# A graph network's second edge loop: VectorE's four-tile comparisons split into one instruction per tile

## The chip, the cores and the metric

The kernel runs on one core of one Trainium2 chip. The metric is the device time of one execution in microseconds. The core's engines run side by side: TensorE (PE), VectorE (DVE), ScalarE (ACT), GpSimd (POOL) and SyncE (SP), each with its own instruction stream; they wait for each other through semaphores.

## The reference: what is computed

Two graph layers run over 6250 nodes with 256 features and 106250 edges (`src`, `dst`). In short:

```
# layer 0: messages of the source rows, weighted by edge attributes, summed by target
x = layernorm(x + sum_by_dst(message0(x[src], attr)) )
# layer 1: batch norm h, then a sum by target and a sum by source
a_in  = segment_sum((h @ W_in  + b_in )[src] * iw, dst)
a_out = segment_sum((h @ W_out + b_out)[dst] * ow, src)
xi = concat(a_in, a_out) @ W_x2i + b_x2i ;  hh = h @ W_h2h
h  = new_gate + input_gate * (h - new_gate)      # sigmoid and tanh of the halves of xi + hh
x  = layernorm(x + h)
```

The linear maps are applied after the sums, so the edge loops only move and add rows of 257 words (256 features and a one).

## The kernel before, in words

**Tiles and blocks.** Nodes form 49 blocks of 128. Edges, sorted by target, form 928 tiles of 128; two tiles (a pair) belong to one block. A sum by node is a matmul: a 128x128 one-hot matrix, "edge row p belongs to local node e", times the 128 edge rows. The one-hot comes from a comparison on DVE: each edge's local node number (`SLOC`, one number a partition and tile) against `iota_row`, the row 0..127. Four tiles (`U = 4`) are a group, four groups (`R = 4`) a round; there are 58 rounds.

**Before the edited stretch.** The first edge loop (layer 0, L1160 on DVE) makes its one-hots at L1171, one instruction a tile, and its products at L1181, one a tile. The next stretch (the `out_round` loops) writes, for every edge, the weighted target row to `edge_rows` in device memory, ordered by source.

**The last edge loop ("loop over x1").** It has two sides.
- *Target side* (`in_group`), a group g: POOL gathers four tiles of rows of x1 by source with indirect DMAs (L521) into `rows_buf`, as soon as DVE has put the indices (L1137, `in_index`, a round ahead) and PE has finished the group four before. DVE compares (L1414) into `onehot[g % 2]`. ScalarE scales these by the edge weights (L675) into `onehot_w`. PE multiplies (L909). DVE adds the two pair sums, which are two groups old, into `acc` (L1404).
- *Source side* (`out_sums`), a group g: SyncE loads four tiles of `edge_rows` into a ring of three (`out_ring`, L383), when PE has finished the group g-3. DVE compares the local source number that lies in each row's last word (L1429) into `hot_out[g % 2]` (which the trace calls wbig; `out_ring` it calls msg). PE multiplies (L919), and DVE adds (L1409).

In 38 rounds both sides run: PE and DVE each go through in 0, out 0, out 1, in 1, out 2, in 2, out 3, out 4, in 3, out 5, in this order. A mixed round finishes the source side. In the 17 rounds after it the node blocks' source parts are made between the target groups (PE L928 to L938, DVE `part_made` L1438 to L1443, ScalarE L681 and L686). The last 2 rounds have the target side alone. At the head of each round DVE reads the round's block numbers into registers (L1133, L1397).

The waits that matter here: PE starts `in_group` g when ScalarE's scaled one-hots are there, the gathers have landed and DVE's adds of that group are done (L904 to L906). It starts `out_group` g when the comparison, the load and the adds of that group are done. DVE does `out_sums` g only when PE has finished source group g-2, so that `hot_out`'s buffer is free, and the load has landed (L1426, L1427). ScalarE waits for `s_flags1`, which the comparison raises (L671):

```python
def weigh(i, r):
    act.wait_ge(s_flags1, R * i + r + 1)
    act.wait_ge(k["sums"], R * i + r + R - 1)
    for u in range(U):
        w = srt[:, bass.ds(UT * i + U * r + u, 1), WIN]
        ins = nc.scalar.activation(onehot_w[:, r % 2, u, :], onehot[:, r % 2, u, :], ACT.Copy, scale=w)
    ins.then_inc(k["scaled"], 1)
```

## Time and profile before

| | |
|---|---|
| time, median of 3 runs | 4361.5 us (4358.7 to 4365.75) |
| the profiled execution's own time | 4360.9 us |
| its span, first to last instruction | 4359.2 us |
| mean granted TensorE clock | 0.913 of full speed |
| first edge loop, some | 240 to 1460 us |
| `out_round` loops, some | 1612 to 2800 us |
| both sides together, 38 rounds, some | 2834 to 3650 us |
| target side with node parts, some | 3690 to 4084 us |

A profile gives one execution. Its views put the instructions of a line together (how many, how long they kept the engine busy, mean length of one, idle time of the engine in front of them and what ended it), list them in order of time, or add them up by stretches of the span. "Issue" as the end of an idle time means that the profile shows nothing that was waited for. In a group of overlapping instructions the busy time is the time covered, and less than count times length.

### The profile page before, as it was taken

Reading aid. Unit: us, or ns where it says so; the run is one execution under the profiler, and the core shown is the slowest. Engines: PE = TensorE matmul, PEld = TensorE weight load, DVE = VectorE, ACT = ScalarE, POOL = GpSimd, SP = SyncE. Lnnn points to the kernel's source line nnn. Section 1 sums busy time; section 2 is a strip of 40 time slices with the busy share of each in tenths; the row PEclk is TensorE's granted clock in tenths of the full one; section 3 lists DMA queues with packets and bytes.
Section 4 is the critical chain, followed back from the end, with each engine's and each line's share of the span. In section 5 each row is a group of like instructions: output and inputs, shape, how many; then the busy total and the mean of one; then the engine's idle time right before and its main releaser. Section 6 shows DMA issues by size and latency. Waiting matters only on the chain.

```text
span 4359.2 us, 73316 instructions
## 1 busy us (share of the span) xinstructions
PE 3263.3 (75%) x12521; PEld 2386.3 (55%) x12522; DVE 2900.2 (67%) x7383; ACT 1777.7 (41%) x5411; POOL 2971.3 (68%) x3056
## 2 busy tenths in 40 slices
PE   8857777777776787566666666588888888888788
PEld 3345555555555675455554455377777776455432
DVE  7578888888887564555555555466666665454468
ACT  7266666666666223333333333322222222232233
POOL 6567777777777227777777777777777777666611
PEclk9989999999999899878878888799999999898789
DMA  2045554333336772222222222377878877555754
GB/s 87 24 112 110 110 110 106 103 103 103 102 103 92 175 231 103 102 103 102 103 102 103 102 103 103 114 235 243 248 242 243 248 243 209 152 156 156 123 158 153
DMA packets 385094, 612.64 MB, mean 141 GB/s; under 512 B 180498, under 2 KB 206844, under 8 KB 384796
## 3 DMA queue, kind: packets, MB, share of 16 engines
q0 software_dynamic: 133632, 366.51, 29.8%
q1 hardware_dynamic: 251420, 245.67, 18.7%
q8 instruction: 14, 0.23, 0.0%
q14 instruction: 28, 0.23, 0.0%
HBM read 419.54 MB, written 192.40 MB: 140 GB/s over the span
## 4 chain that ended last, share of the span: by engine, by line
PE 26%; issue 21%; POOL 17%; DMA 15%; DVE 12%; ACT 4%; DVEq 3%; ACTq 1%; POOLq 1%; SPq 0%
POOL rows_buf L521 13%; DMA edge_rows<-rows_buf,idx_out 8%; PE ps L909 5%; PE ps L938 4%; PE ps L849 4%; PE ps L919 4%; DMA msg<-edge_rows 3%; POOL msg L472 2%; DMA rows_buf<-x_rows,idx_stage 2%; PE ps L809 2%; DMA rows_buf<-in_x,idx_stage 2%; PE ps L834 2%; ACT rows_buf L645 2%; DVE msg L1298 1%; POOL edge_rows L555 1%
## 5 line engine op out<-in xcount | busy, mean ns | idle before, releaser
L521 POOL DMA_INDIRECT rows_buf<-x_rows,idx_stage x928 | 957.7, 1032 | 368.1 <-issue 219.7
L521 POOL DMA_INDIRECT rows_buf<-in_x,idx_stage x928 | 907.3, 978 | 324.1 <-issue 275.2
L555 POOL DMA_INDIRECT edge_rows<-rows_buf,idx_out x928 | 914.3, 985 | 301.8 <-issue 200.6
L784 PE MATMUL ps<-rows_buf,onehot_w 128*128 128x256 f32 x1856 | 584.0, 397 | 364.6 <-DVE acc L1150 249.1
L645 ACT ACTIVATE rows_buf<-ps,srt 128x257 f32<-128x257 f32 x928 | 399.1, 476 | 794.9 <-PE ps L849 534.0
L614 ACT ACTIVATE msg<-rows_buf,srt 128x64 f32<-128x64 f32 x2088 | 523.8, 334 | 411.3 <-DMA rows_buf<-in_x,idx_stage 408.1
L909 PE MATMUL ps<-rows_buf,onehot_w 128*128 128x257 f32 x1856 | 504.4, 419 | 218.1 <-ACT onehot_w L675 165.3
L784 PEld LDWEIGHTS ps<-rows_buf,onehot_w 128*128 128x128 f32 x1856 | 339.3, 193 | 494.4 <-DVE acc L1150 312.9
L675 ACT ACTIVATE onehot_w<-onehot,srt 128x128 f32<-128x128 f32 x928 | 296.5, 390 | 758.1 <-DVE onehot L1414 737.6
L849 PE MATMUL ps<-acc,onehot 128*128 x1856 | 576.9, 467 | 3.2 <-ACT rows_buf L645 3.1
L786 PE MATMUL ps<-msg,onehot 128*128 128x256 f32 x1856 | 559.1, 383 | 0.0
L909 PEld LDWEIGHTS ps<-rows_buf,onehot_w 128*128 128x128 f32 x1856 | 373.4, 208 | 321.2 <-DVE acc L1404 180.9
L834 PE MATMUL ps<-ident,loc_stage 128*128 128x128 f32 x928 | 180.4, 328 | 405.0 <-DVE loc_stage L1289 404.6
L849 PEld LDWEIGHTS ps<-acc,onehot 128*128 128x128 f32 x1856 | 426.1, 241 | 73.9 <-issue 4.0
L919 PE MATMUL ps<-msg,wbig 128*128 128x257 f32 x1856 | 441.4, 387 | 3.3 <-DVE acc L1409 3.1
L919 PEld LDWEIGHTS ps<-msg,wbig 128*128 128x128 f32 x1856 | 359.6, 194 | 62.9 <-DVE acc L1409 8.2
L834 PEld LDWEIGHTS ps<-ident,loc_stage 128*128 128x128 f32 x928 | 118.1, 160 | 501.6 <-DVE loc_stage L1289 493.1
L786 PEld LDWEIGHTS ps<-msg,onehot 128*128 128x128 f32 x1856 | 357.6, 193 | 50.8
L1327 DVE COPY rows_buf<-srt 128x4 f32 (+1 forms) x232 | 40.6, 175 | 434.6 <-DMA edge_rows<-rows_buf,idx_out 434.6
L1150 DVE TENSOR_TENSOR acc<-acc,ps 128x512 f32 x468 | 317.7, 679 | 6.6 <-PE ps L786 6.2
L619 ACT ACTIVATE onehot_w<-onehot,srt 128x128 f32<-128x128 f32 x928 | 292.8, 386 | 6.7 <-DVE onehot L1171 6.7
L1181 DVE TENSOR_TENSOR prod<-rows_buf,srt 128x192 f32<-128x192 f32 x928 | 271.4, 355 | 5.6
(244 smaller groups left out, 4345.0 us busy)
## 6 DMA issues: line engine op xcount, KB each, us to landing
msg<-edge_rows SPq DMA_DIRECT2D x232, 516.0 KB, 4.9
edge_rows<-prod SPq DMA_DIRECT2D x104, 258.0 KB, 8.1
gate_parts<-msg SPq DMA_DIRECT2D x49, 512.0 KB, 3.3
srt<-gate_parts SPq DMA_DIRECT2D x49, 512.0 KB, 3.3
rows_buf<-in_x,idx_stage POOLq DMA_INDIRECT x928
edge_rows<-rows_buf,idx_out POOLq DMA_INDIRECT x928, 2.5
rows_buf<-x_rows,idx_stage POOLq DMA_INDIRECT x928
srt<-rec_list SPq DMA_DIRECT2D x464, 8.0 KB
```

Source lines behind the costliest of these rows:

```text
L521: pool.indirect_dma_start(out=rows_buf[:, U * r + u, 0:width], out_offset=None, in_=table, in_offset=bass.IndirectOffsetOnAxis(ap=idx_stag ...
L555: pool.indirect_dma_start(out=rows_dram, out_offset=bass.IndirectOffsetOnAxis(ap=idx_out[:, r, u:u + 1], axis=0), in_=rows_buf[:, U * r + ...
L614: nc.scalar.activation(msg[:, r % 2, u, MUL * m:MUL * m + MUL], rows_buf[:, U * r + u, 0:MUL], ACT.Copy, scale=cm)
L645: nc.scalar.activation(rows_buf[:, U * r + u, 0:XD], ps[2 + u][:, 0:XD], ACT.Copy, scale=w).then_inc(o["ready"], 1)
L675: ins = nc.scalar.activation(onehot_w[:, r % 2, u, :], onehot[:, r % 2, u, :], ACT.Copy, scale=w)
L784: pe.matmul(bank[:, 0:D], onehot_w[:, r % 2, u, :], rows_buf[:, U * r + u, 0:D], start=u % 2 == 0, stop=False, skip_group_check=True)
L786: ins = pe.matmul(bank[:, D:2 * D], onehot[:, r % 2, u, :], msg[:, r % 2, u, :], start=False, stop=u % 2 == 1, skip_group_check=True)
L834: ins = pe.transpose(ps[r % 2][:, P * u:P * u + P], loc_stage[:, r % 2, u:u + 1].to_broadcast([P, P]), ident[:, :])
L849: pe.matmul(ps[2 + u][:, 0:XD], onehot[:, r % 2, u, :], acc[:, bass.ds(AD * blocks[2 * r + u // 2], XD)], start=True, stop=True).then_inc( ...
L909: ins = pe.matmul(bank[:, 0:XD], onehot_w[:, r % 2, u, :], rows_buf[:, U * r + u, 0:XD], start=u % 2 == 0, stop=u % 2 == 1, skip_group_che ...
L919: ins = pe.matmul(bank[:, 0:XD], hot_out[:, n % 2, u, :], out_ring[n % 3][:, XR * u:XR * u + XD], start=u % 2 == 0, stop=u % 2 == 1, skip_ ...
L1150: V.tensor_tensor(to, to, ps[pair][:, :], ALU.add).then_inc(k0["added"], 1)
```

## The change

In `in_group` (target side) and `out_sums` (source side) of the loop over x1, the one comparison over four tiles, 128x512 elements with both inputs broadcast, becomes four comparisons over 128x128, one a tile. The semaphore is raised by the fourth. Waits, buffers, results and all other engines' streams stay as they are.

```diff
             def in_group(i, r, blocks):
-                t = bass.ds(UT * i + U * r, U)
                 dve.wait_ge(k1["scaled"], R * i + r + 1)
-                V.tensor_tensor(onehot[:, r % 2, :, :], srt[:, t, SLOC:SLOC + 1].to_broadcast([P, U, P]),
-                                iota_row[:, :].unsqueeze(1).to_broadcast([P, U, P]), ALU.is_equal
-                                ).then_inc(s_flags1, 1)
+                for u in range(U):
+                    one = bass.ds(UT * i + U * r + u, 1)
+                    ins = V.tensor_tensor(onehot[:, r % 2, u:u + 1, :],
+                                          srt[:, one, SLOC:SLOC + 1].to_broadcast([P, 1, P]),
+                                          iota_row[:, :].unsqueeze(1), ALU.is_equal)
+                ins.then_inc(s_flags1, 1)
...
                 loc = out_ring[n % 3].rearrange("p (u f) -> p u f", f=XR)[:, :, XD:XR]
-                V.tensor_tensor(hot_out[:, n % 2, :, :], loc.to_broadcast([P, U, P]),
-                                iota_row[:, :].unsqueeze(1).to_broadcast([P, U, P]), ALU.is_equal
-                                ).then_inc(qs["hot"], 1)
+                for u in range(U):
+                    ins = V.tensor_tensor(hot_out[:, n % 2, u:u + 1, :], loc[:, u:u + 1, :].to_broadcast([P, 1, P]),
+                                          iota_row[:, :].unsqueeze(1), ALU.is_equal)
+                ins.then_inc(qs["hot"], 1)
```

## Rows read from the trace of the kernel before

**Rows 1.** The page, busy us and share of the span.

```profile
PE 3263.3 (75%) x12521; PEld 2386.3 (55%) x12522; DVE 2900.2 (67%) x7383; ACT 1777.7 (41%) x5411; POOL 2971.3 (68%) x3056
```

**Rows 2.** Stretches: length, then busy PE, PEld, DVE, ACT, POOL, clock, DMA share, GB/s.

```profile
2840.00:3640.00 800.00, 689.82 (x2992) 572.55 (x2990) 535.85 (x1269) 190.92 (x598) 617.68 (x591) 0.98 0.80 245
2982.60:3005.20 22.60, 19.63 (x80) 16.10 (x80) 14.33 (x34) 5.12 (x16) 17.53 (x17) 0.92 0.78 237
3155.70:3176.40 20.70, 17.72 (x80) 15.01 (x80) 14.33 (x34) 5.11 (x16) 16.13 (x16) 1.00 0.80 246
...
4070.00:4157.00 87.00, 59.49 (x163) 38.45 (x162) 29.00 (x70) 19.96 (x61) 48.61 (x49) 0.68 0.86 97
```

**Rows 3.** Groups by line, 2840 to 3640: count, busy us, mean ns, idle before.

```profile
L521 POOL DMA_INDIRECT rows_buf<-x_rows,idx_stage x591 | 618.2, 1046 | 184.1 <-issue 137.8 <-DVE idx_stage L1137 36.0 <-PE ps L909 10.4
...
L909 PE MATMUL ps<-rows_buf,onehot_w 128*128 128x257 f32 x1192 | 299.0, 395 | 105.7 <-ACT onehot_w L675 81.9 <-DMA rows_buf<-x_rows,idx_stage 23.3
...
L1429 DVE TENSOR_TENSOR wbig<-msg,iota_row 128x512 f32<-128x512 f32 x225 | 155.2, 690 | 109.9 <-DMA msg<-edge_rows 81.7 <-PE ps L919 27.8
...
L1414 DVE TENSOR_TENSOR onehot<-srt,iota_row 128x512 f32<-128x512 f32 x149 | 102.7, 689 | 98.2 <-issue 98.2
```

**Rows 4.** One round in order of time: start us, length us.

```profile
3155.72 0.69 DVE L1414 TENSOR_TENSOR onehot<-srt,iota_row 128x512 f32<-128x512 f32 x1 [2.69 <-issue]
...
3156.33 0.42 DVE L1404 TENSOR_TENSOR acc<-acc,ps 128x257 f32 x1
3156.64 1.28 ACT L675 ACTIVATE onehot_w<-onehot,srt 128x128 f32<-128x128 f32 x4 [4.99 <-DVE onehot L1414]
...
3157.24 0.69 DVE L1429 TENSOR_TENSOR wbig<-msg,iota_row 128x512 f32<-128x512 f32 x1
3157.54 1.21 POOL L521 DMA_INDIRECT rows_buf<-x_rows,idx_stage  x1 [0.30 <-issue]
...
3158.14 2.00 PE L909 MATMUL ps<-rows_buf,onehot_w 128*128 128x257 f32 x8 [2.63 <-ACT onehot_w L675]
...
3166.27 0.69 DVE L1429 TENSOR_TENSOR wbig<-msg,iota_row 128x512 f32<-128x512 f32 x1 [1.16 <-DMA msg<-edge_rows]
...
3168.23 0.69 DVE L1429 TENSOR_TENSOR wbig<-msg,iota_row 128x512 f32<-128x512 f32 x1 [0.36 <-DMA msg<-edge_rows]
...
3170.41 0.41 DVE L1404 TENSOR_TENSOR acc<-acc,ps 128x257 f32 x1
3170.58 0.95 POOL L521 DMA_INDIRECT rows_buf<-x_rows,idx_stage  x1 [0.30 <-issue]
...
3172.07 0.69 DVE L1429 TENSOR_TENSOR wbig<-msg,iota_row 128x512 f32<-128x512 f32 x1 [0.67 <-DMA msg<-edge_rows]
...
3176.43 0.69 DVE L1414 TENSOR_TENSOR onehot<-srt,iota_row 128x512 f32<-128x512 f32 x1 [2.68 <-issue]
```

**Rows 5.** First edge loop: groups by line (300 to 1400), then order of time.

```profile
L521 POOL DMA_INDIRECT rows_buf<-in_x,idx_stage x860 | 838.4, 975 | 261.9 <-issue 255.8 <-PE ps L786 6.1
...
L1171 DVE TENSOR_TENSOR onehot<-srt,iota_row 128x128 f32<-128x128 f32 x856 | 192.0, 287 | 3.9
...
900.93 0.93 DVE L1171 TENSOR_TENSOR onehot<-srt,iota_row 128x128 f32<-128x128 f32 x4
901.97 0.17 DVE L1137 CAST idx_stage<-srt 128x4 int32 x1
902.20 1.17 DVE L1181 TENSOR_TENSOR prod<-rows_buf,srt 128x192 f32<-128x192 f32 x4
...
902.79 1.13 POOL L521 DMA_INDIRECT rows_buf<-in_x,idx_stage  x1 [0.30 <-issue]
```

**Rows 6.** Head of a round with node parts, in order of time.

```profile
3804.09 0.69 DVE L1414 TENSOR_TENSOR onehot<-srt,iota_row 128x512 f32<-128x512 f32 x1 [1.31 <-issue]
...
3805.01 1.28 ACT L675 ACTIVATE onehot_w<-onehot,srt 128x128 f32<-128x128 f32 x4 [2.10 <-DVE onehot L1414]
...
3806.51 3.79 PE L909 MATMUL ps<-rows_buf,onehot_w 128*128 128x257 f32 x8 [4.21 <-ACT onehot_w L675]
```

## The prediction, made blind

> **What bounds the kernel now.** The page's busy row comes first: over the span TensorE (PE) is busy 75%, GpSimd (POOL) 68%, VectorE (DVE) 67% [rows 1]. No engine fills the span, so the edited stretch has to be read alone. The comparisons run only in the last edge loop: 38 rounds in which the target and the source side run together, one mixed round, 17 rounds with the target side and the node parts, 2 with the target side alone. In the table by stretches, the first of these (800 us of it) has PE busy for 690, POOL for 618, DVE for 536 [rows 2].
>
> The grouped lines then show which of them is really full. POOL's 591 gathers at L521 are busy 618.2 us and idle 184.1 us in front, 802 us together in a window of 800: it issues one gather after another, 1046 ns and some 0.31 us between them, and waits for nothing else to speak of [rows 3]. 149 target comparisons make 37.25 rounds, so a round takes 800 / 37.25 = 21.48 us; 16 gathers at (618.2 + 184.1) / 591 = 1.357 us take 21.7. DVE's waits stand in the same rows: 81.7 us for the loads of edge rows and 27.8 for PE, both before L1429, about 2.9 us a round. PE waits 81.9 us for the scaled one-hots and 23.3 us for gathers [rows 3].
>
> The timeline of one undisturbed round, 3155.72 to 3176.43 or 20.71 us, shows how the three hang together [rows 4]. DVE goes through ten groups in program order and is about two groups ahead of PE. It has spare time at three places: 1.16 us before the source comparison n=3, 0.36 before n=4, 0.67 before n=5, each time for an edge-row load, and SyncE issues that load only when PE has finished a group three places earlier. Then DVE reads its block numbers into registers (2.69 us before the next L1414), ScalarE starts 0.92 us after that comparison starts, and PE, idle for 2.63 us by then, starts 2.42 us after it. So there are two limits close together: this closed loop at 20.7 us, and POOL's pace of 21.7, which makes some gathers late. Some rounds also lose time at the lower clock: 2982.60 to 3005.20 took 22.60 us at a mean granted clock of 0.92, the round above 20.7 at 1.00 [rows 2]; that is a stretch at the 1.2 GHz level inside a round otherwise at 2.4. The mean of 21.48 is thus 0.77 us over the undisturbed round, 29 us in 38 rounds.
>
> **What the change costs on DVE.** Each of 464 instructions of 128x512 becomes four of 128x128. The shape and form exist already in the first edge loop, L1171. There one takes 287 ns, but 856 of them are busy for only 192.0 us, 224 ns each, because they overlap; four in a row cover 0.93 us instead of 4 x 0.287, so they start (0.93 - 0.29) / 3 = 0.21 us apart [rows 5]. In the round above, what follows the old comparison starts 0.61 us after it (L1414 at 3155.72, the add L1404 at 3156.33). Three starts of 0.20 to 0.21 use up the same 0.61 us, so the extra cost of a group is the fourth tile's own slot. Its lower bound is 0.20, the spacing itself. Its upper bound is the one case in the rows where something else followed and nothing that the profile names held it: from 900.93 to L1137 at 901.97 is 1.04 us [rows 5], 0.43 more than 0.61. I take 0.28 for the target side, which has register work per tile and in the add that follows, and 0.21 for the source side, whose addresses are constants and whose queue can run ahead.
>
> The Trainium skill has a rule against this change, in "VectorE: DVE Perf Modes", section "The DRAIN you can't avoid": the next DVE instruction cannot issue until the pipe of the previous one is empty, so one should minimise the number of instructions. By it four tiles would take 4 x 0.287 = 1.15 us, 0.54 more than now. The rows do not bear it out, since tiles start 0.21 us apart while one takes 0.287.
>
> **What of it lies on the path.** I shift the round of rows 4. At first everything on PE moves by 0.21: the flag for ScalarE comes with the fourth tile, at 3 x 0.205 + 0.29 = 0.90 us instead of 0.69. Up to n=3 DVE has three groups of each side in front: 3 x 0.28 + 3 x 0.21 = 1.47 us later, less the wait of 1.16, is 0.31 later. n=4: 0.31 + 0.21 - 0.36 = 0.16, but the load lands 0.21 later because PE is, so 0.21. n=5: 0.21 + 0.21 + 0.28 - 0.67 = 0.03, again 0.21 by the load. After its own fourth tile and the unchanged register reads, the next round's first comparison is 0.42 late. Undisturbed round: 20.71 + 0.41 = 21.12 us, and 38 x 0.41 = **+15.6 us**. With 0.20 everywhere it stays at +0.4, because the loads set it; with 0.43 everywhere it is 2.58 - 1.16 = 1.42, 1.49, 1.68 and at the end 2.1 us, +80 us in all.
>
> **What it gives back on POOL.** A gather that starts inside a comparison is held: 1.21 us at 3157.54, inside L1429, against 0.95 at 3170.58, inside the add L1404, one of whose inputs is in PSUM [rows 4]. The comparison of 0.69 us is what holds it. The mean of 1046 ns against 0.95 us says that 16 gathers lose 1.5 us a round. In the first edge loop, where comparisons and products are already per tile, the gather's mean is 975 ns [rows 5]; the one that started inside four products at 902.79 took 1.13, though 0.58 us of the four were still to come. So with short instructions the hold ends with the current tile, and I take 975 ns: 16 x (0.975 + 0.31) = 20.6 us, under the new 21.12. The late gathers should go.
>
> The Trainium skill says this in "SBUF — State Buffer", section "SBUF: two separate sides": a DVE instruction with two SBUF inputs and GpSimd exclude each other from a shared port pair for a whole instruction. The trace agrees, with 1.21 against 0.95 us.
>
> What the late gathers cost now: PE's 23.3 us of waits are no full loss, since the wait for ScalarE in the same rounds is then shorter. I take half, **-12 us**; nothing at the least, and at most all of the 29 us above the undisturbed round.
>
> **The other stretches.** In the 17 rounds with node parts, each round has one place where the comparison is on PE's path: L1414 at 3804.09, ScalarE 0.92 later, PE at 3806.51 after 4.21 us idle [rows 6]. The later flag costs 0.21 there, 17 x 0.21 = **+3.6 us**. The other comparisons of such a round lie between DVE's waits for PE. The last stretch, 4070 to 4157, moves its gathers with the DMA engines busy 0.86 and a clock of 0.68 [rows 2]; a one-hot that is 0.21 late is covered by the gather, and costs at most 8 x 0.21 = 1.7 if it is not. PE's gap at the head of a round grows from 2.6 us to some 2.9, and I add **+3 us** for two or three more stretches at the lower clock (one costs about 22.60 - 20.71 = 1.9 us).
>
> **The sum.** 15.6 - 12 + 3.6 + 3 = +10 us on the profiled execution's own 4360.9 us (span 4359.2). It lies within 1 us of the median of 4361.5, so the forecast is **4371 us**. A change of 0.2% is 8.7 us, about what a measurement of this kernel tells from none.
>
> **Rivals.**
> - *The forecast* (0.40): the closed loop lengthens a little more than the gathers give back; 4360 to 4386.
> - *The port decides* (0.27): POOL was the pace of the stretch and DVE's additions vanish in its waits. Rounds fall from 21.48 to 21.12 if all disturbance goes with the late gathers: 38 x 0.36 = -13.7, +3.6, so 4351. If the loads also land earlier, down to POOL's 20.6: -33 + 3.6, 4332. For it: POOL is full now [rows 3]. Against: the undisturbed round at 20.71 is below POOL's pace already, and its loop gets longer. It wins from the point where the disturbances that vanish are worth over 19 us.
> - *All hidden* (0.13): gain and cost cancel; 4358 to 4365.
> - *Dearer tiles* (0.12): sequencer work behind the last tile isn't covered, 0.43 us per group; 80 - 12 + 3.6, 4433, or 4400 with it on the target side alone. By the drain rule: 10 x 0.54 less 2.2 us of waits, 3.2 us a round, 4475; its share of the 0.12 is 0.02.
> - *More rounds at the lower clock* (0.08): PE's longer gap drops the clock in most rounds; twenty more at 1.9 us are +38, near 4405.
>
> **Numbers.** The range leaves out the bottom of the port case and the top of the two dear ones: 4340 to 4400. Slower: 0.27 of the forecast, 0.01, 0.12 and 0.08, 0.48. Within 0.2%: 0.13 + 0.04 + 0.10 = 0.27. Faster: 0.23 + 0.02 = 0.25. The forecast's own range stands above, since both signs hold much of the chance.
>
> **What the changed profile would show.** The comparisons near 287 ns, x928 each, and DVE's busy time up by about 464 x 0.21 = 96 us, less its waits before the source comparison, which fall from 81.7 us to under 40. Gathers in the first stretch near 975 ns, PE's waits for them under 10 us. The start of one round's first comparison to the next's near 21.1 us in undisturbed rounds and 21.6 in the mean. PE's wait for ScalarE up from 81.9 us. I am wrong if four tiles plus the gap behind them cover less than 0.8 or more than 1.0 us, if gathers stay above 1.02 us, or if clock losses change by more than ten rounds.

## The result, and the profile after

The change made the kernel slower: 4421.5 us (median of 4 runs, 4409.7 to 4423.8) against 4363.6 us for the kernel before on the same chip (4358.7 to 4368.5). The ratio is 1.0127, with a 95% interval of [1.0105, 1.0149]. The forecast was 4371 us with a range of 4340 to 4400, so the sign is the one forecast and the size is not: +58 us where +10 was said. The profiled execution took 4420.4 us, span 4418.4, so the two spans differ by 59.2 us.

The page's busy row, as [rows 1]:

```profile
PE 3295.8 (75%) x12521; PEld 2398.6 (54%) x12522; DVE 2995.0 (68%) x8775; ACT 1780.0 (40%) x5411; POOL 2917.9 (66%) x3056
```

DVE has 1392 more instructions (464 x 3) and 94.8 us more busy time, POOL has 53.4 us less, and PE has 32.5 us more, though it runs the same 12521 matmuls. The mean granted clock fell from 0.913 to 0.907, which over the two spans is some 30 us more lost to the lower clock.

The groups by line of the stretch 2840 to 3640, as [rows 3] (count, busy us and mean ns, idle before and what ended it); in the changed file the target comparison is L1415 and the source comparison L1432:

```profile
L521 POOL DMA_INDIRECT rows_buf<-x_rows,idx_stage x565 | 544.2, 963 | 259.3 <-issue 146.8 <-PE ps L909 60.6 <-DVE idx_stage L1137 51.9
...
L909 PE MATMUL ps<-rows_buf,onehot_w 128*128 128x257 f32 x1128 | 302.2, 414 | 109.2 <-ACT onehot_w L675 109.0
...
L1432 DVE TENSOR_TENSOR wbig<-msg,iota_row 128x128 f32<-128x128 f32 x847 | 189.8, 286 | 76.4 <-DMA msg<-edge_rows 52.9 <-PE ps L919 23.1
...
L1415 DVE TENSOR_TENSOR onehot<-srt,iota_row 128x128 f32<-128x128 f32 x564 | 126.8, 286 | 92.2 <-issue 92.2
```

Three things can be read from these rows against [rows 3]. The gathers fell from 1046 to 963 ns, PE waits for none of them any more, and POOL now waits 60.6 us for PE where it waited for nothing to speak of. So POOL is off the path, as the forecast had it. The pauses between the gathers say it more sharply: the usual one is 0.305 us, and in the 38 rounds of the kernel before only 3 of 600 gathers came after a longer one, in the changed kernel 88 of 608. The tiles take 286 ns each but 224 ns of busy time per tile (189.8 / 847). And PE's own matmul has become slower, from 395 to 414 ns for the same shape.

The same two stretches in both kernels, cut at the heads of rounds: the 38 rounds with target and source side, and the 16 rounds after the mixed one, with the node parts. Columns as in [rows 2]: length, busy PE, PEld, DVE, ACT, POOL, granted clock, DMA share, GB/s. First before:

```profile
2831.00:3646.00 815.00, 699.33 (x3026) 580.66 (x3027) 545.85 (x1292) 194.18 (x608) 627.84 (x602) 0.97 0.80 243
3671.00:4091.00 420.00, 346.14 (x1092) 210.32 (x1092) 204.13 (x449) 126.48 (x353) 264.90 (x262) 0.89 0.53 155
```

Then the changed kernel:

```profile
2830.00:3692.00 862.00, 728.21 (x3027) 591.40 (x3028) 622.51 (x2431) 194.18 (x608) 585.22 (x608) 0.95 0.75 231
3713.00:4149.00 436.00, 351.50 (x1092) 212.26 (x1092) 218.18 (x642) 127.83 (x353) 259.18 (x258) 0.87 0.51 148
```

The work per row is the same (3027 matmuls, 1092 matmuls). The first stretch got 47 us longer and the second 16 us, and the granted clock fell in both. A clock of 0.95 over 862 us stands for 862 x 2 x 0.05 = 86 us at the 1.2 GHz level; summed from the clock's own records it is 90.0 us in the changed kernel and 46.2 before. In the second stretch it is 109.2 and 92.2 us.

One round of the changed kernel in order of time (start us, length us, what, idle before and what ended it), against [rows 4]:

```profile
3155.42 0.90 DVE L1415 TENSOR_TENSOR onehot<-srt,iota_row 128x128 f32<-128x128 f32 x4 [2.65 <-issue]
...
3156.23 0.41 DVE L1404 TENSOR_TENSOR acc<-acc,ps 128x257 f32 x1
...
3156.54 1.28 ACT L675 ACTIVATE onehot_w<-onehot,srt 128x128 f32<-128x128 f32 x4 [4.97 <-DVE onehot L1415]
...
3158.08 2.96 PE L909 MATMUL ps<-rows_buf,onehot_w 128*128 128x257 f32 x8 [2.65 <-ACT onehot_w L675]
...
3163.54 0.90 DVE L1432 TENSOR_TENSOR wbig<-msg,iota_row 128x128 f32<-128x128 f32 x4 [1.00 <-PE ps L919]
...
3178.59 0.49 DVE L1415 TENSOR_TENSOR onehot<-srt,iota_row 128x128 f32<-128x128 f32 x2 [2.65 <-issue]
```

The add behind the comparison starts 0.81 us after it instead of 0.61: the group costs 0.20 more, which is one more tile slot. PE's gap at the head is 2.65 us in this round, hardly more than the 2.63 in the round of [rows 4]. That round was one of the longer ones of the kernel before, though: the median of this gap over the 38 rounds is 2.30 us before and 2.63 us in the changed kernel. The eight matmuls behind it take 2.96 us where they took 2.00 (from 3158.24 to 3161.70 the mean granted clock is 0.60, part of the time 1.2 GHz), and at 3163.54 VectorE waits 1.00 us for PE and no longer for the edge-row load. The round takes 23.17 us.

What PE waited for in the 38 rounds (us in total, times, longest), first before and then in the changed kernel:

```profile
PE ps L909 <- ACT onehot_w L675: 96.1, 49, 14.3
PE ps L909 <- DMA rows_buf<-x_rows,idx_stage: 24.9, 16, 2.4
```

```profile
PE ps L909 <- ACT onehot_w L675: 130.3, 75, 14.6
```

The longest of each, 14.3 and 14.6 us, lies in the first round. The clock's records tell where the stretches at 1.2 GHz begin. In the changed kernel 23 begin in these rounds, each within 1.5 us of the end of a ScalarE wait of 2.6 to 3.3 us at the head. In the kernel before there are 10: five at the head in the same way (waits of 2.2 to 3.0 us), five within 1.4 us after a wait of 1.9 to 2.2 us for gathers. The change did away with the second kind and made many more of the first.

### The profile page after: what moved, and what is told of

Read it like the earlier page. It is cut to its first block, busy times and chain, and to the rows that moved or that the text cites. A ratio compares the mean times of both kernels' runs of the same rounds, so it can differ in the third digit from the quotient of the medians.

```text
span 4418.4 us, 75392 instructions
## 1 busy us (share of the span) xinstructions
PE 3295.8 (75%) x12521; PEld 2398.6 (54%) x12522; DVE 2995.0 (68%) x8775; ACT 1780.0 (40%) x5411; POOL 2917.9 (66%) x3056
## 4 chain that ended last, share of the span: by engine, by line
PE 24%; issue 21%; POOL 17%; DMA 15%; DVE 13%; ACT 4%; DVEq 4%; ACTq 1%; POOLq 1%; SPq 0%
POOL rows_buf L521 14%; DMA edge_rows<-rows_buf,idx_out 8%; DMA msg<-edge_rows 4%; PE ps L909 4%; PE ps L938 4%; PE ps L849 4%; PE ps L919 4%; POOL msg L472 2%; PE ps L809 2%; DMA rows_buf<-in_x,idx_stage 2%; PE ps L834 2%; ACT rows_buf L645 2%; DVE msg L1298 2%; DVE onehot L1415 1%; DVE wbig L1432 1%
## 5 line engine op out<-in xcount | busy, mean ns | idle before, releaser
L521 POOL DMA_INDIRECT rows_buf<-x_rows,idx_stage x928 | 904.7, 975 | 480.4 <-issue 237.7
L909 PE MATMUL ps<-rows_buf,onehot_w 128*128 128x257 f32 x1856 | 524.0, 431 | 237.3 <-ACT onehot_w L675 212.1
L919 PE MATMUL ps<-msg,wbig 128*128 128x257 f32 x1856 | 450.0, 389 | 12.6 <-DVE acc L1409 11.8
L1415 DVE TENSOR_TENSOR onehot<-srt,iota_row 128x128 f32<-128x128 f32 x928 | 208.8, 287 | 135.7 <-issue 134.6
```

The lines of the kernel that those rows point to most:

```text
L521: pool.indirect_dma_start(out=rows_buf[:, U * r + u, 0:width], out_offset=None, in_=table, in_offset=bass.IndirectOffsetOnAxis(ap=idx_stag ...
L909: ins = pe.matmul(bank[:, 0:XD], onehot_w[:, r % 2, u, :], rows_buf[:, U * r + u, 0:XD], start=u % 2 == 0, stop=u % 2 == 1, skip_group_che ...
L919: ins = pe.matmul(bank[:, 0:XD], hot_out[:, n % 2, u, :], out_ring[n % 3][:, XR * u:XR * u + XD], start=u % 2 == 0, stop=u % 2 == 1, skip_ ...
```

## The experiments

Each kernel was profiled, and timed against the kernel before on the same chip; the ratios compare medians of several executions. The table puts all of them beside each other. "First" is the sum of the 38 rounds and "second" that of the 16 node-part rounds, both from the profiled execution, measured from one head of a round (the read of its block numbers) to the next. "Low" is the time in them at 1.2 GHz, summed from the clock's records, and "rounds" how many of the 38 have such a stretch. These columns are one execution each, and it isn't always a typical one: the profiled execution lies 16.2 us under the median of its runs in e5, 14.3 under in e3, 12.4 under in e8 and 14.3 above in e13. And e10 and e11, which change nothing in the 38 rounds, show 4.5 and 6.9 us more there than the kernel before. So a difference in "first" of some 7 us or less tells nothing.

| kernel | ratio to before [95%] | first us (low; rounds) | second us (low) |
|---|---|---|---|
| before | 1 | 814.8 (46.2; 11) | 419.6 (92.2) |
| changed | 1.0127 [1.0105, 1.0149] | 862.3 (90.0; 24) | 435.8 (109.2) |
| e1 target side only | 1.0047 [1.003, 1.0065] | 835.6 (72.3; 18) | 434.4 (109.2) |
| e2 source side only | 1.0038 [1.0025, 1.005] | 827.4 (59.6; 16) | 433.7 (109.2) |
| e3 two instructions of two tiles | 1.0045 [1.0027, 1.0063] | 816.3 (45.3; 11) | 433.9 (109.2) |
| e4 changed + 8 matmuls in PE's gap | 0.9976 [0.9966, 0.9986] | 819.5 (4.4; 1) | 407.8 (30.7) |
| e5 before + the same 8 matmuls | 0.9943 [0.9926, 0.9959] | 817.3 (29.3; 7) | 384.0 (3.4) |
| e6 before + DVE memset of 128 columns | 1.0052 [1.0034, 1.0071] | 824.6 (52.4; 14) | 434.9 (109.2) |
| e7 changed, comparison with one tensor input | 1.0118 [1.0089, 1.0148] | 857.9 (83.5; 23) | 433.9 (109.2) |
| e8 e7 with the weight in the comparison | 1.0204 [1.0185, 1.0224] | 879.0 (106.9; 30) | 435.5 (109.2) |
| e9 before + DVE memset of 384 columns | 1.0267 [1.0249, 1.0285] | 900.8 (128.1; 28) | 434.5 (109.2) |
| e10 target side split after the 38 rounds only | 1.0052 [1.0031, 1.0072] | 819.3 (52.5; 13) | 434.5 (109.2) |
| e11 before + pause ahead of the node-part rounds | 1.0007 [0.9995, 1.0018] | 821.7 (53.4; 14) | 419.9 (94.9) |
| e12 e3 + 8 matmuls | 0.9946 [0.9929, 0.9962] | 806.5 (11.5; 1) | 413.2 (47.7) |
| e13 before + DVE memset of 240 columns | 1.0127 [1.011, 1.0144] | 857.5 (86.7; 23) | 435.9 (109.2) |
| e14 e2 + the pause of e11 | 1.0072 [1.0049, 1.0094] | 832.8 (65.6; 17) | 434.7 (110.2) |
| e15 e3 + 12 matmuls | 0.9929 [0.9912, 0.9946] | 805.3 (5.5; 1) | 404.1 (23.9) |

### e1 and e2: each half alone

```diff
# e1: the target comparison as in the change, the source comparison as before
# e2: the source comparison as in the change, the target comparison as before
                 loc = out_ring[n % 3].rearrange("p (u f) -> p u f", f=XR)[:, :, XD:XR]
-                V.tensor_tensor(hot_out[:, n % 2, :, :], loc.to_broadcast([P, U, P]),
-                                iota_row[:, :].unsqueeze(1).to_broadcast([P, U, P]), ALU.is_equal
-                                ).then_inc(qs["hot"], 1)
+                for u in range(U):
+                    ins = V.tensor_tensor(hot_out[:, n % 2, u:u + 1, :], loc[:, u:u + 1, :].to_broadcast([P, 1, P]),
+                                          iota_row[:, :].unsqueeze(1), ALU.is_equal)
+                ins.then_inc(qs["hot"], 1)
```

> The change on the target side alone (L1414 split, L1429 as before). Theory C (part of the loss is PE's clock): the rounds with node parts lose all of what they lost, +16 us, because only the target side runs there; in the first stretch, where the round was +1.2 us longer, the source side's share falls away, so +10 to +25 us; in sum +26 to +41 us, 4390 to 4405. Rival D (the loss is DVE's work alone, 0.2 us for each of 464 groups, put down evenly): half of the 58 us, +29, 4393, with the stretch of 38 rounds at 4/10 of its 47 us.

> The change on the source side alone (L1429 split, L1414 as before). Both theories: nothing is lost in the rounds with node parts, where there is no source side. Theory C: PE's start at the head of a round is not later by ScalarE's path, and DVE's spare time before the source comparisons takes up much of 6 x 0.2 us a round; the clock stretches in the 38 rounds stay near 11; time 4363 to 4380. Rival D: 6/10 of the 47 us of the first stretch, +28, 4391.

Timed, the halves cost 0.47% and 0.38%, together 0.85%, and the whole 1.27%. e1's 4390.8 us is where both theories had it and decides nothing; e2's 4387.3 us lies above the 4380 of Theory C, as its low clock comes in 16 rounds and its node-part rounds got longer too. In the 38 rounds the halves cost 20.8 and 12.6 us and the whole 47.5, so there is more than their sum in it. In the second stretch it is the other way round: each half costs nearly all of it (14.8 and 14.1 of 16.2 us). For e2 that is odd, as the code of these rounds isn't touched by it; e10, e11 and e14 below follow it up.

### e3: two instructions of two tiles

```diff
-                V.tensor_tensor(onehot[:, r % 2, :, :], srt[:, t, SLOC:SLOC + 1].to_broadcast([P, U, P]), ...
+                for u in range(0, U, 2):
+                    two = bass.ds(UT * i + U * r + u, 2)
+                    ins = V.tensor_tensor(onehot[:, r % 2, u:u + 2, :],
+                                          srt[:, two, SLOC:SLOC + 1].to_broadcast([P, 2, P]), ...
# and the same for the source comparison
```

> Both comparisons as two instructions of two tiles (128x256). By the spacing of the rows (0.53 us of elements and 0.07 an instruction) a group costs DVE 0.07 us more than one instruction, a third of the full split. Theory C (a later start of PE at the head of a round brings more 1.2 GHz): a third of the delay, so 4363 to 4385, with the 1.2 GHz time in the 38 rounds between 40 and 70 us. Rival D: a third of 58 us, 4383. The gathers' mean falls only part of the way from 1046 ns, to 1000 or so.

The groups by line, 2840 to 3640:

```profile
L521 POOL DMA_INDIRECT rows_buf<-x_rows,idx_stage x597 | 580.1, 972 | 220.4 <-issue 155.4 <-DVE idx_stage L1137 42.7 <-PE ps L909 22.4
L909 PE MATMUL ps<-rows_buf,onehot_w 128*128 128x257 f32 x1200 | 299.8, 393 | 103.6 <-ACT onehot_w L675 103.4
```

The gathers are as short as with four instructions (972 ns), and a group costs only 0.065 us more. The 38 rounds stay at 816.3 us: the relief on POOL is had for nearly nothing, and yet it brings nothing by itself. In the profiled execution all of the loss (14.3 us) is in the second stretch. That execution is 14.3 us faster than the median of its runs, so where the rest of the 0.45% lies isn't shown. The expected 4363 to 4385 us of Theory C and the 4383 of Rival D both fit the 4385.3 us.

### e4 and e5: work in PE's gap, in the changed kernel and in the one before

PE gets eight matmuls at the head of each round, into a part of a PSUM bank that nobody reads, so that it isn't idle while it waits for the first scaled one-hot. VectorE's adds of the second group wait for them.

```diff
             def in_group(i, r):
+                if r == 0:
+                    for _ in range(8):
+                        ins = pe.matmul(ps[2][:, 384:512], ident[:, :], ones[:, :], start=True, stop=True, ...)
+                    ins.then_inc(s_fill, 1)
                 pe.wait_ge(k1["scaled"], R * i + r + 1 + 2)
...
                 dve.wait_ge(k1["sums"], R * i + r + R - 1)
+                if r == 1:
+                    dve.wait_ge(s_fill, i + 1)
```

> The changed kernel, and eight 128x128 matmuls whose result nobody reads, at the head of every round, where PE waits for the scaled one-hots. DVE, ScalarE, GpSimd and the loads have the work of the changed kernel. Theory C: PE at 1.2 GHz falls from 85 us in the 38 rounds to under 30, and the time by at least 20 us, to 4400 or below (to 4350 if the rounds with node parts keep their clock too). Rival D: the time stays within 8 us of 4421, since DVE has the same work.

> The kernel before, with the same eight matmuls at the head of every round. Theory C: 46 us of 1.2 GHz in the 38 rounds and 92 us in the 16 with node parts shrink, and about half of what vanishes comes back: 4310 to 4350. The distance between this and the changed kernel with the matmuls is then what the split costs without the clock: 15 to 30 us. Rival D: within 8 us of 4363, and the distance stays 58 us.

The two stretches of e4, the changed kernel with the matmuls:

```profile
2829.00:3648.00 819.00, 758.04 (x3635) 633.77 (x3636) 621.44 (x2431) 194.20 (x608) 582.72 (x608) 1.00 0.79 243
3670.00:4077.00 407.00, 352.81 (x1352) 225.93 (x1353) 218.50 (x639) 127.63 (x353) 258.05 (x257) 0.96 0.55 158
```

And of e5, the kernel before with them:

```profile
2832.00:3649.00 817.00, 757.70 (x3632) 649.03 (x3632) 545.30 (x1291) 194.23 (x608) 630.34 (x602) 0.98 0.79 242
3673.00:4057.00 384.00, 340.20 (x1357) 218.93 (x1358) 204.26 (x449) 126.52 (x353) 264.60 (x262) 1.00 0.59 169
```

This pair carries most of the answer. With 304 matmuls more in the same 38 rounds (608 in the trace, which shows each of these fp32 matmuls as two), the changed kernel needs 42.8 us less for them (862.3 to 819.5), because the time at 1.2 GHz falls from 90.0 to 4.4 us. The kernel before gains nothing from the same matmuls there (814.8 to 817.3), though it too has 16.9 us less of low clock. And with the matmuls in both kernels the whole change costs 2.2 us in the 38 rounds (817.3 to 819.5), where it cost 47.5. That isn't the price of the split at an equal clock, since e5 still has 29.3 us at 1.2 GHz and e4 only 4.4. Over the whole kernel the distance between e5 and e4 is 11.8 us by the medians (4344.0 and 4355.8), under the 15 to 30 expected, and 22.6 us in the profiled executions.

The groups by line say why the kernel before doesn't gain. In e5, 2840 to 3640:

```profile
L522 POOL DMA_INDIRECT rows_buf<-x_rows,idx_stage x590 | 618.2, 1048 | 183.3 <-issue 136.3 <-DVE idx_stage L1143 38.7 <-PE ps L915 8.3
...
L915 PE MATMUL ps<-rows_buf,onehot_w 128*128 128x257 f32 x1194 | 297.4, 392 | 54.9 <-DMA rows_buf<-x_rows,idx_stage 45.7 <-ACT onehot_w L676 8.5
```

In e4:

```profile
L522 POOL DMA_INDIRECT rows_buf<-x_rows,idx_stage x595 | 570.6, 959 | 230.8 <-issue 157.3 <-DVE idx_stage L1143 59.4 <-PE ps L915 14.0
...
L915 PE MATMUL ps<-rows_buf,onehot_w 128*128 128x257 f32 x1191 | 294.0, 389 | 50.4 <-ACT onehot_w L676 50.4
...
L1440 DVE TENSOR_TENSOR wbig<-msg,iota_row 128x128 f32<-128x128 f32 x889 | 200.6, 287 | 37.9 <-DMA msg<-edge_rows 37.0 <-PE ps L925 0.9
```

In e5 PE waits 45.7 us for gathers, and POOL goes from one gather straight to the next: of 601 in the 38 rounds two came after a pause of more than the usual 0.305 us. So 16 x (1.048 + 0.305) = 21.6 us is what POOL needs for a round, and the mean round is 21.51 (POOL runs up to four groups ahead, and 601 gathers instead of 608 were issued in these rounds). A round that is faster on PE only ends in a wait for POOL, so time lost to the clock costs little as long as POOL is the pace. In the changed kernel no gather is late and POOL itself waits 60.6 us for PE, so POOL's pace no longer covers what PE loses to the clock.

What is left of low clock in e5 is of the other kind. Six stretches at 1.2 GHz begin in its 38 rounds, none at the head, and all of them 0.3 to 1.2 us after a wait of 1.9 to 2.2 us for gathers late in the round. One of them, PE in order of time, and the stretch behind it (columns as in [rows 2]):

```profile
3144.00 3.42 PE L915 MATMUL ps<-rows_buf,onehot_w 128*128 128x257 f32 x8 [2.20 <-DMA rows_buf<-x_rows,idx_stage]
```

```profile
3144.42:3147.83 3.41, 3.41 (x10) 2.68 (x9) 1.80 (x5) 1.28 (x4) 2.51 (x3) 0.50 0.70 256
```

### e6, e9 and e13: the cost on VectorE without the relief on POOL

A memset of a tile that nobody reads goes ahead of each comparison, which stays one instruction. It costs DVE time as the split does, and doesn't make the comparison into shorter instructions.

```diff
+        filler = sb("filler", [P, P])          # e9: [P, 384], e13: [P, 240]
...
+                V.memset(filler[:, :], 0.0)    # ahead of the target comparison
                 V.tensor_tensor(onehot[:, r % 2, :, :], ...
...
+                V.memset(filler[:, :], 0.0)    # ahead of the source comparison
                 V.tensor_tensor(hot_out[:, n % 2, :, :], ...
```

> The kernel before, unsplit, with a 128x128 memset on a scratch tile in front of each comparison on either side: about 0.2 us more DVE work and a 0.2 us later flag in each group, as with the split, but the comparison still holds the gathers for 0.69 us. If the relief of the gathers is worth something, this is slower than the changed kernel's 4421, by up to 12 us by my estimate (up to 29 at most); if it is worth nothing, the same within 8 us. Gathers' mean stays near 1046 ns. Both theories: slower than before by 50 us or more.

> The last filler run mis-sized its filler: the memset took 0.08 us and the comparison behind it only 0.545 instead of 0.606, so a group cost DVE 0.02 us more and the flag came 0.08 later. Here the memset is three times as wide, 0.20 us by its rate, so a group costs about 0.2 us more, like the split, but the unsplit comparison still holds the gathers. If what the changed kernel gained on GpSimd was worth something, this one is slower than 4421, by up to 12 us as I forecast; if it was worth nothing, within 8 us of 4421. 1.2 GHz time in the 38 rounds: above 80 us, as in the changed kernel.

> The kernel before with a 128x240 memset on a scratch tile ahead of each comparison: by the two filler runs (0.082 us at 128 columns, 0.295 at 384) it takes 0.175 us, with the 0.545 of the comparison behind it 0.11 us more than before and the flag 0.17 later; the memset may hold the gathers too. If the split's relief of the gathers was worth 12 us, then this, with a smaller DVE cost than the split's 0.2 but no relief, comes to about the changed kernel's time, 4405 to 4430; if the relief was worth nothing, it follows the DVE cost alone, 4390 to 4400.

The 128-column memset was a poor match: it takes 0.082 us from start to start, and the comparison behind it starts its follower after 0.545 instead of 0.606 us, so a group costs 0.02 more up to there and not 0.20. e13 and e9 have wider memsets, which take 0.175 and 0.295 us: up to the follower's start a group costs 0.11 and 0.23 more. There is a second part: a memset starts later behind an add than the comparison did (0.40, 0.42 and 0.45 us after the add's start instead of 0.34; the split's first tile still 0.34). With it a group costs 0.08, 0.19 and 0.34 us more in e6, e13 and e9, and 0.20 in the split. The group of the gathers and of PE's target matmuls in e13, 2840 to 3640:

```profile
L522 POOL DMA_INDIRECT rows_buf<-x_rows,idx_stage x562 | 627.2, 1116 | 174.0 <-issue 128.0 <-DVE idx_stage L1138 38.7 <-PE ps L910 7.2
L910 PE MATMUL ps<-rows_buf,onehot_w 128*128 128x257 f32 x1128 | 301.5, 413 | 131.9 <-ACT onehot_w L676 99.9 <-DMA rows_buf<-x_rows,idx_stage 31.6 <-issue 0.2
```

So e13 has the split's cost on VectorE and no relief on POOL, and it is exactly as slow as the change (1.0127 both; in the 38 rounds 857.5 against 862.3 us). e9 came out at 4476.7 us, far above the 4421 to 4433 expected, as its group costs more than the 0.2 us it was meant to and its gathers are the longest of all.

It would be tempting to read from this that the relief on POOL was worth nothing. The three runs can't tell, because the memsets hold the gathers too: their mean is 1060 ns in e6, 1115 in e13 and 1195 in e9 over the 38 rounds, against 1045 before. In all three POOL goes on without a pause (6, 2 and 2 gathers in some 600 come after more than the usual 0.305 us), and its pace alone gives 16 x (1.115 + 0.305) = 22.7 us a round in e13 and 16 x (1.195 + 0.305) = 24.0 in e9; the mean rounds are 22.57 and 23.70. These kernels are slow at POOL's pace, and the changed kernel is slow with POOL waiting. They show that a longer gather is paid nearly in full where POOL is the pace, and put no price on VectorE's work.

### e7 and e8: cheaper forms of the comparison

```diff
# e7, both sides
-                    ins = V.tensor_tensor(onehot[:, r % 2, u:u + 1, :], srt[:, one, SLOC:SLOC + 1].to_broadcast([P, 1, P]), ...
+                    ins = V.tensor_scalar(onehot[:, r % 2, u, :], iota_row[:, :], srt[:, one, SLOC], None, ALU.is_equal)
# e8: the source side as e7; the target side writes the scaled one-hot itself, ScalarE's weigh is gone
+                dve.wait_ge(k1["sums"], R * i + r + R - 1)
+                    ins = V.tensor_scalar(onehot_w[:, r % 2, u, :], iota_row[:, :], srt[:, one, SLOC],
+                                          srt[:, one, WIN], ALU.is_equal, ALU.mult)
+                ins.then_inc(k1["scaled"], 1)
```

> Per tile as in the changed kernel, but as tensor_scalar: iota_row compared with the tile's local numbers as a per-partition scalar, one tensor input instead of two. The 128x512 tensor_scalar at L1389 takes 481 ns in the trace where a two-input instruction of that shape takes 690. If a 128x128 one starts every 0.14 us, four of them cost 0.56 us, less than the 0.61 of the one instruction before; then Theory C expects PE's start no later than before, 1.2 GHz time no more than before, and 4345 to 4363. If they start 0.2 us apart as the two-input form does, 4400 to 4421.

> As e7, and on the target side the same instruction multiplies by the edge weight (is_equal, then mult, with two per-partition scalars) straight into the scaled one-hot; ScalarE's 928 scalings in this loop are left out of the kernel since nothing needs them. It takes 1.5 us (ScalarE's 1.28 and its hand-over) out of the path from the comparison to PE at the head of each round. Theory C: PE's idle time there falls from 2.6 to 1.1 us and the 1.2 GHz time in the 38 rounds to under 20 us; time 4300 to 4340. Rival D: only DVE's own work counts, so the same as e7 within 8 us.

Neither form brought the gain hoped for. With one tensor input the tiles start 0.196 us apart instead of 0.202, so e7 came out as its second case had it (4400 to 4421; 4408.3 us) and behaves as the change does. e8 took 4448.5 us where 4300 to 4340 was expected. The Trainium skill says in "VectorE: DVE Perf Modes", section "Mode 2×_2P — use both read ports for one tensor", that fp32 tensor_scalar gets twice the rate of fp32 tensor_tensor; at 128 columns these runs don't bear it out. In e8 the comparison with two scalars starts every 0.27 us. PE's target matmuls in e8, 2840 to 3640:

```profile
L904 PE MATMUL ps<-rows_buf,onehot_w 128*128 128x257 f32 x1112 | 304.2, 421 | 109.5 <-DVE acc L1399 109.1
...
L1410 DVE TENSOR_SCALAR onehot_w<-iota_row,srt 128x128 f32<-128x128 f32 x552 | 164.0, 361 | 101.3 <-issue 95.6
```

Though ScalarE's 1.28 us are gone from the chain, PE is idle for as long as before in front of these matmuls, and now it is VectorE that ends the wait. The comparison now writes the buffer that PE reads and can no longer run ahead of PE's sums, and it is dearer by 0.07 us a tile; either could have taken the place of the step removed, and they weren't separated. 30 of 38 rounds have a stretch at 1.2 GHz.

### e10, e11 and e14: what made the node-part rounds longer

```diff
# e10: the change on the target side only, and only outside the 38 rounds
-                    in_group(i, r, blocks)
+                    in_group(i, r, blocks, False)     # the one instruction of before
# e11: the kernel before, with 5 memsets ahead of the node-part rounds; e14: e2 with the same
+            for _ in range(5):
+                own.ordered(V.memset(filler[:, :], 0.0))
             with dve.Fori(PART0, PART0 + NB // 3) as i:
```

> The 38 rounds with both sides as before; the target side's comparison split only from the mixed round on. Theory P (the rounds with node parts fall into a slower pattern by the split itself): 26.2 us a round becomes 27.1 to 27.3, so 4363 + 16 = 4379. Rival Q (the pattern depends on how the loop is entered, since the source-side-only kernel showed 27.1 us with these rounds untouched): anywhere from 4363 to 4379, and e11, which changes nothing in them, moves as much. By my forecast's reasoning it was 3.6 us: 4367.

> The kernel before with five memsets on a scratch tile, some 1.5 us in all, on DVE once, ahead of the rounds with node parts. Rival Q: the pattern of these 16 rounds changes from 26.2 us a round, to 27.1 or more (+14 us, 4377) or to less; Theory P: the rounds stay at 26.2 us and the time within 3 us of 4363.

> The source-side-only kernel (4387) with five memsets of about 0.3 us, once, ahead of the rounds with node parts. If these rounds' pattern depends on the entry (Rival Q), they fall back from 27.1 to 26.2 us a round in at least some of the executions: 4373 in the timed runs that do. If they stay at 27.1, the pattern does not hang on so small a shift, and the time is 4387 to 4390.

e10 shows the cost of the second stretch alone: +14.9 us in the profile, and +15.5 us timed (4378.9 against 4363.4), for the target split in the last 20 rounds alone. e2 has the whole second stretch at 433.7 us without the later flag. The pause neither brings the longer rounds about (e11: 419.9 us) nor takes them away (e14: 434.7), so a shift of that size in the moment of entering the stretch isn't what decides.

What did differ in the trace is the read of the block numbers from memory into registers at the head of each round. All reads of that line from 3671 to 4100, duration ns as least, median and most; before:

```profile
L1133 DVEq TENSOR_LOAD <-block_dst x17: 595/605/728, 3671.0 to 4090.6; - x17
```

In the changed kernel:

```profile
L1133 DVEq TENSOR_LOAD <-block_dst x17: 605/1027/1083, 3671.0 to 4094.9; - x17
```

In e2, which doesn't touch the code of these rounds:

```profile
L1133 DVEq TENSOR_LOAD <-block_dst x16: 604/1030/1117, 3678.4 to 4085.0; - x16
```

In e11:

```profile
L1134 DVEq TENSOR_LOAD <-block_dst x17: 599/605/733, 3678.0 to 4097.9; - x17
```

It takes 1.03 us instead of 0.61. In the 38 rounds the same line reads in 0.60 to 0.61 us (median) in every kernel; only the node-part rounds differ. There the medians fall into two groups with nothing between them: 604 to 605 ns in the kernel before, e5 and e11, and 1018 to 1047 ns in the changed kernel and the thirteen other experiments, all of which have more instructions for DVE to compute in one of the two loops. So the first comparison of the round comes later: 2.31 us after the last cast in the changed kernel and in e4, 2.33 in e2, 1.90 before and in e5. The Trainium skill has a floor of some 600 ns for such a load in "DMA: Bandwidth & Descriptors", section "Latency and other measured facts"; the fast ones of this trace lie on it, at 605. Where the clock holds, that delay and the flag account for nearly all of it: among the rounds without low clock, e4 takes 24.63 us and e5 23.94, 0.69 more, against 0.42 for the load and 0.20 for the flag. Where it doesn't, all rounds of the stretch come out alike near 27.2 us, and ten kernels of the table have exactly 109.2 us at 1.2 GHz in them.

### e12 and e15: two tiles an instruction, and the matmuls

```diff
# e3, and the matmuls of e4 at the head of each round; e15:
-                    for _ in range(8):
+                    for _ in range(12):
```

> Two instructions of two tiles on both sides, with the eight matmuls at the head of each round. The gathers were near their free 946 ns with two tiles already (972), at a third of the split's DVE work. If the closed loop of loads, DVE and PE is what is left when the clock is kept, the 38 rounds fall from 21.5 (both kernels with the matmuls) to 21.0 to 21.2, and the whole to 4320 to 4335, the fastest so far. If it is again 21.5, 4344 as the kernel before with the matmuls.

> As the two-tile version with matmuls at the head of each round (4337), with twelve instead of eight of them, about 0.85 us more work in a gap of 2.6 us (38 rounds) and 4.2 us (16 rounds). If the 48 us at 1.2 GHz left in the 16 rounds go, 15 to 25 us less, 4312 to 4322. If the matmuls now reach past the gap, they delay PE by up to 0.3 us in each of the 38 rounds: 4337 to 4350.

The two stretches of e15, and its target matmuls from 2840 to 3640:

```profile
2840.00:3646.00 806.00, 783.02 (x3942) 674.03 (x3943) 570.55 (x1673) 194.24 (x608) 588.24 (x608) 1.00 0.81 247
3668.00:4072.00 404.00, 364.78 (x1486) 238.81 (x1487) 209.21 (x512) 127.47 (x353) 257.76 (x257) 0.97 0.56 160
```

```profile
L915 PE MATMUL ps<-rows_buf,onehot_w 128*128 128x257 f32 x1205 | 291.3, 384 | 11.9 <-ACT onehot_w L676 11.9
```

With the clock held, the 38 rounds take 806.5 us in e12 and 805.3 in e15, 11 to 12 less than in e5 (817.3), which has the gathers of 1048 ns and goes at POOL's pace. So the shorter gathers are worth something once PE's loop is short enough to use them, though part of it can be the clock (11.5 and 5.5 us low against 29.3). Of the whole time little of that is left: e15 has the lowest ratio, 0.9929, but its interval overlaps those of e12 (0.9946) and of e5 (0.9943), so that it beats e5 isn't shown. e12 took 4337.1 us where 4320 to 4335 was expected, and the four further matmuls of e15 brought less than the 15 to 25 us expected (its ratio is 0.0017 lower, some 7 us). Both have the slower second stretch (413.2 and 404.1 against 384.0 in e5). Keeping the two-tile comparisons to the 38 rounds alone need not cure that: e2 changes only those rounds and has the slower second stretch too. It wasn't run.

## Why the prediction was wrong, point by point

- **What bounds the kernel** was read rightly: POOL's pace and a closed loop of VectorE, ScalarE and PE just beneath it. e5 shows the one (PE waits 45.7 us for gathers, and a better clock brings nothing in its 38 rounds), e4 the other (no gather is late). The 21.7 us that the prediction gives for POOL follow from the length of the window whatever POOL does in it; that POOL was the pace is shown by its pauses, 3 of 600 longer than 0.305 us.
- **The cost on DVE** was right. Tiles start 0.20 us apart, the group costs one slot more (0.20 on both sides, where I took 0.28 and 0.21), and DVE's busy time rose by 94.8 us against 96. The dearer tiles (0.43) fell. The rule of the Trainium skill in "VectorE: DVE Perf Modes", "The DRAIN you can't avoid", would put the starts 0.286 us apart; the measured 0.20 decides against it here. The same section says that a next instruction that isn't held starts earlier, and the 0.20 us is on that side.
- **The gathers** were right: 963 ns against 975, with PE's waits for them gone. The size of the relief, -12 us, isn't shown by any run for the changed kernel. The 12.0 us by which e15 is shorter than e5 in the 38 rounds come near, but its clock is better too (5.5 against 29.3 us low).
- **The closed loop**, +15.6 us, has no clean measurement, and what there is says that it was too small. e4 against e5 gives +2.2 us in the 38 rounds for this term and the relief together, where the forecast had 15.6 - 12 = +3.6, and +0.43 a round in rounds without a low stretch (21.13 to 21.56) against +0.41. That agreement is luck: e5 goes at POOL's pace and has seven rounds of low clock, so neither figure is the loop's. Better is e4 against e12, both with the eight matmuls and with POOL waiting: in rounds without low clock 21.56 against 21.11 us, 0.45 for 0.14 us more a group, where the forecast's way of shifting the round gives an estimated 2 x 0.14 = 0.28. The waits before the source comparison are 37.9 us in e4, under the 40 forecast, and 76.4 in the changed kernel, 23.1 of them for PE. The changed kernel's 14 rounds without a low stretch average 21.64 us, where the kernel before has 20.80 in 27, so they are 0.84 longer and not 0.41. Only one of the 14 follows another such round (21.43 us), so the loop is hardly ever seen undisturbed there; what the surplus consists of wasn't separated.
- **The step that failed** is the one on the clock: "PE's gap at the head of a round grows from 2.6 us to some 2.9, and I add +3 us for two or three more stretches at the lower clock". The gap did grow about as forecast, from a median of 2.30 to 2.63 us. What was wrong is what follows from it: there were thirteen more such rounds in the 38, not two or three, 24 instead of 11 (the prediction had more than ten as a sign of being wrong), with 90.0 us at 1.2 GHz instead of 46.2. By the rounds' means, 13 x (23.3 - 21.64) = 21.6 us of the 47.5 are due to their number and the other 25.9 to longer rounds of both kinds. e4 says how much of it hangs on the clock: filling the gap takes back 42.8 us. I had counted the lower clock as an addend, a few rounds at 1.9 us each. But the kernel before had such a loss already, and POOL's pace hid it: its rounds with a low stretch took 23.02 us, those between them 20.80, and the mean, 21.44, was set by POOL's pace. Once the change took POOL off the path, no shorter rounds made up for the long ones, and there were more of them.
- **What such time costs**: from the changed kernel to e4, 85.6 us less at 1.2 GHz made the 38 rounds 42.8 us shorter, 0.50 us per us. The Trainium skill has the same factor in "TensorE: Matmul & The Clock Gate", section "HAM oscillation — how this bites in real kernels", where the extra wall time is the cold time x (1 - 1.2/2.4). But from the kernel before to e5, 16.9 us less made them 2.5 us longer. The factor fits where PE is on the path; where POOL is the pace, less low clock brought no shorter time.
- **The node parts**, +3.6 us, were mis-sized: +16.2 us. The later flag is there (0.20 a round). The read of the block numbers adds 0.42 us a round, which no row of before could show, and with it goes a clock low for 109.2 us in the 16 rounds instead of 92.2. The flag isn't needed for that: e2 has the slow read and not the flag, the same 109.2 us, and 14.1 of the 16.2 us.
- **The rivals.** "More rounds at the lower clock" (0.08, near 4405) named the mechanism that decided, and its reason too, PE's longer gap; it had twenty more such rounds, and there were thirteen. It left out that the rounds that lose clock are no longer made up for behind POOL, and the node parts, so that it came out near 4405. "The port decides" (0.27) missed that with the late gathers gone PE's loop and the low clock set the time. The 0.08 was too little for a stretch where 11 of 38 rounds lost clock already and POOL's pace hid it.

The account of the 59.2 us of span: +47.5 in the 38 rounds, -4.1 in the mixed round, +16.2 in the 16 node-part rounds, -0.8 in the last three, +0.4 elsewhere.

**What stays open.** Why the read of the block numbers takes 0.61 us in some kernels and 1.03 in others: every kernel with more DVE work in the 38 rounds' loop (e2) or in the node parts' loop (e10) has the slow one, e11, with five more instructions between the loops, the fast one, and nothing in the trace names the cause. And which rounds lose the clock: in the kernel before, the changed one, e3 and e5 each stretch at 1.2 GHz in the 38 rounds begins at a wait of PE of 1.9 to 3.3 us, most of them at the head, and with a longer median gap at the head more rounds have one (2.30 us and 11 rounds before, 2.43 and 18 in e1, 2.63 and 24 changed). But the order isn't strict (2.40 us and 11 rounds in e3, 2.42 and 16 in e2), and within one kernel rounds with a gap of the same length have it or not. That the gap at the head is a place where it begins is shown by e4, e5, e12 and e15, in which none begins there; that it isn't the only one, by e5.

## What to carry to other kernels

Before a change takes an engine off the path, look at what its slack was hiding: here GpSimd's pace had covered TensorE's time at 1.2 GHz, and a cost of 0.2 us per group on VectorE turned into 58 us, most of it in rounds that nothing covered any more. When TensorE waits at the same place in every round and the granted clock is below 1 there, put unread matmuls into the gap first (eight of them gave 0.6% before any other change) and judge the other change with them in place. A relief that costs little (two instructions instead of four) showed in the 38 rounds only together with a held clock. And look at what the engine that you load was doing to the others: a test with more work on VectorE made GpSimd's gathers longer, and so measured GpSimd.

## What the runs showed of the hardware

- In the node-part rounds a register load from memory by VectorE's sequencer took 604 to 605 ns (median) in three kernels and 1018 to 1047 in all others, in e2 with the code of its own loop unchanged.
- Ten kernels with different code have the same 109.2 us at 1.2 GHz in the 16 node-part rounds, and 433.7 to 435.9 us for them.
- In the 38 rounds the clock fell to 1.2 GHz at TensorE waits of 1.9 to 3.3 us, whatever was waited for: ScalarE at the head of a round, or a gather late in it (2.20 us at 3144.00 in e5, the clock at 0.50 from 3144.42).
- Four 128x128 comparisons in place of one of 128x512 brought the mean gather from 1046 to 963 ns, two of 128x256 to 972.
- A memset on VectorE holds the gathers as a comparison does, although it reads no tensor: 1187 ns in the mean with 384 columns ahead of each comparison, in e9 from 2840 to 3640:

```profile
L522 POOL DMA_INDIRECT rows_buf<-x_rows,idx_stage x536 | 636.1, 1187 | 165.9 <-issue 123.8 <-DVE idx_stage L1138 37.8 <-PE ps L910 4.4
```
